# Moving weight-quantization steps from the output projection into query tiles 8 to 11

### What is the reference?

```python
Q = (x @ Wq + bq) * scale; K = (x @ Wk + bk) * scale; V = x @ Wv + bv
Qr = transpose(Q.reshape(B*H, dk, L)); Kr = K.reshape(B*H, dk, L)
w  = softmax(Qr @ Kr)
a  = (w @ transpose(V.reshape(B*H, dv, L))).reshape(B, L, D)
x  = layernorm(x + a @ Wo + bo)
def quantize(W):
    return clip(round(W / (mean(abs(W)) + 1e-5)), -1, 1)
h  = relu(x @ quantize(W1).T + b1)
x  = layernorm(x + h @ quantize(W2).T + b2)
```

### What was edited?

The two steps after each row group of the output projection are no longer emitted; instead the query tiles 8 to 11 emit four steps each in place of two. A block still takes 40 steps, so each block begins with the same step as before. In block 1 the finalize step and the quant steps 65 to 71 now fall in tiles 10 and 11. In block 3 the list ends in tile 4 as before.

```diff
                 wp[("a2dup", qtg)] = (sG, ad)
                 emit_qstep()
                 emit_qstep()
+                if 8 <= qt < 12:
+                    emit_qstep()
+                    emit_qstep()
 
             for tc in range(4):
...
                     deferred_ln.append((emit_ln1_a, emit_ln1_b))
-                emit_qstep()
-                emit_qstep()
 
         while qstate["i"] < len(qsteps):
             emit_qstep()
```

### What does the profiler show before the change?

The page is one execution under the profiler, slowest core; times in us unless marked ns, Lnnn a source line. Parts: engine busy times, 40 slices in busy tenths (PEclk is TensorE's granted clock), DMA queues, the critical chain, the costliest instruction groups (busy, mean ns, idle before and its releaser), DMA issues.

```text
span 3386.0 us, 40735 instructions; the slowest of 8 cores (3376.8 to 3386.0 us)
## 1 busy us (share of the span) xinstructions
PE 2745.7 (81%) x12064; PEld 893.2 (26%) x12064; DVE 914.6 (27%) x1371; ACT 1947.6 (58%) x2307; POOL 153.4 (5%) x282
## 2 busy tenths in 40 slices
PE   0899999837999998248999996177999994899998
PEld 0322222213222222012222221022222221344443
DVE  0212212242122223321333223321321112333433
ACT  0099999800999998003999994006999991000000
POOL 3000000000000000000000000000000000000000
PEclk9899999968999999668999998578999996999999
DMA  8411111134012111342112212250120006721011
GB/s 112 69 30 34 42 45 45 33 103 72 24 44 62 45 33 54 91 76 40 54 61 80 59 59 63 86 78 25 55 63 8 8 8 127 123 76 57 25 50 44
DMA packets 171946, 191.59 MB, mean 57 GB/s; under 512 B 113248, under 2 KB 129632, under 8 KB 171616
## 3 DMA queue, kind: packets, MB, share of 16 engines
q1 hardware_dynamic: 141536, 158.37, 18.7%
q0 software_dynamic: 30208, 30.62, 5.3%
HBM read 125.93 MB, written 37.88 MB: 48 GB/s over the span
## 4 chain that ended last, share of the span: by engine, by line
ACT 47%; PE 22%; issue 11%; DMA 10%; DVE 5%; SPq 2%; ACTq 1%; POOL 1%; DVEq 0%; POOLq 0%
ACT PT L537 46%; PE ps_sb L790 7%; PE ps_pv L736 6%; PE ps_pv L435 4%; DMA Wch<-W 3%; DMA x_bf<-x 2%; SPq L596 1%; PE ps_tr L476 1%; DMA x_tc<-x 1%; ACTq L29 1%; PE ps_pv L550 1%; PE ps_sb L524 1%; DMA Kd<-Qtm 1%; DMA Qd<-Qtm 1%; PE ps_pv L431 1%
## 5 line engine op out<-in xcount | busy, mean ns | idle before, releaser
L537 ACT ACTIVATE PT<-ps_sb 128x1024 bf16<-128x1024 f32 x2048 | 1889.2, 1105 | 84.5 <-PE ps_sb L529 82.8
L550 PE MATMUL ps_pv<-PT,VsT 128*65 128x512 bf16 x2048 | 829.0, 405 | 20.9 <-ACT PT L537 20.8
L524 PE MATMUL ps_sb<-Qd,Kd 64*128 64x512 bf16 x2048 | 758.8, 376 | 77.9 <-ACT PT L537 70.1
L529 PE MATMUL ps_sb<-Qd,Kd 64*128 64x512 bf16 x2048 | 785.5, 389 | 0.0
L555 PE MATMUL ps_pv<-PT,VsT 128*65 128x512 bf16 x2048 | 778.8, 380 | 0.0
L563 DVE RECIPROCAL rec_sb<-ps_pv 1x512 f32<-1x512 f32 x64 | 214.5, 3352 | 833.2 <-PE ps_pv L555 832.6
L524 PEld LDWEIGHTS ps_sb<-Qd,Kd 64*128 64x128 bf16 x2048 | 185.4, 93 | 928.2 <-issue 928.2
L550 PEld LDWEIGHTS ps_pv<-PT,VsT 128*65 128x65 bf16 x2048 | 221.2, 108 | 514.6 <-issue 514.6
L736 PE MATMUL ps_pv<-x1T,WqT 128*128 128x512 bf16 x1024 | 230.6, 389 | 27.3 <-DMA x1T<-x1bfscr 14.4
L827 ACT ACTIVATE uln<-vareps 128x1 f32<-128x1 f32 x16 | 3.2, 203 | 412.4 <-DVE vareps L823 412.4
L555 PEld LDWEIGHTS ps_pv<-PT,VsT 128*65 128x65 bf16 x2048 | 227.8, 111 | 0.0
(11 more groups left out here) (90 smaller groups left out, 1314.7 us busy)
## 6 DMA issues: line engine op xcount, KB each, us to landing
Wch<-W SPq DMA_DIRECT2D x128, 512.0 KB, 3.8
Qd<-Qtm SPq DMA_DIRECT2D x32, 256.0 KB, 6.1
Kd<-Qtm SPq DMA_DIRECT2D x32, 256.0 KB, 6.1
rec_bc<-recscr POOLq DMA_DIRECT2D x64, 128.0 KB, 2.8
x_tc<-x SPq DMA_DIRECT2D x16, 512.0 KB, 4.1
wqt<-qout SPq DMA_DIRECT2D x64, 128.0 KB, 1.7
wq<-qout SPq DMA_DIRECT2D x64, 128.0 KB, 2.1
x1f<-x1scr SPq DMA_DIRECT2D x16, 512.0 KB, 3.9
```

The source lines that it names most:

```text
L524: sch.add(t, lambda e, cc=cc, qt=qt, hh=hh: e.matmul(ps_sb[:, hh:hh + 512], Kd[0:64, cc * 128:cc * 128 + 128], Qd[0:64, qt * 512:qt * 512 ...
L529: ts = sch.add(t, lambda e, cc=cc, qt=qt, hh=hh: e.matmul(ps_sb[:, hh + 512:hh + 1024], Kd[64:128, (cc + 1) * 128:(cc + 1) * 128 + 128], Q ...
L537: ex = sch.add(sc, lambda e, gg=gg: e.activation(PT[:, (gg % 4) * 1024:(gg % 4) * 1024 + 1024], ps_sb[:, (gg % 2) * 1024:(gg % 2) * 1024 + ...
L550: sch.add(t, lambda e, pg=pg, qtg=qtg: e.matmul(ps_pv[qtg % 2][0:65, :], VsT[:, (2 * pg) * 65:(2 * pg) * 65 + 65], PT[:, (pg % 4) * 1024:( ...
```

### How long did it take before?

| | |
|---|---|
| time, median of 3 executions | 3389.72 us |
| the profiled execution | 3387.52 us |
| its span on the slowest core | 3386.0 us |
| TensorE matmul busy | 2745.7 us, 81% |
| ScalarE busy | 1947.6 us, 58% |
| VectorE busy | 914.6 us, 27% |
| exponentials (L537) | 1889.2 us, 2048 of 1105 ns |

### What was predicted before the run?

ScalarE's exponentials were taken to bound attention, VectorE's steps with their loads and stores the output projection. Gain 168 us less price 68 us, net 100, less 5 us for restarts, gave 3295 us, range 3255 to 3340 us.

### Did it help?

Run time went down by 3.1%.

| | before | after |
|---|---|---|
| time, median of 10 executions | 3389.52 us | 3284.56 us |
| ratio, 95% interval | | 0.9688 [0.9677, 0.9699] |
| the profiled execution | 3387.52 us | 3292.3 us |
| its span on the slowest core | 3386.0 us | 3290.7 us |
| VectorE busy | 914.6 us | 914.5 us |

What follows compares the result with a forecast made beforehand.

Steps and rivals of the forecast that it cites:

- The gain: Output projections of the first three blocks: moving the step pairs out saves 28, 70 and 70 us, 168 us in all.
- The price: Attention tiles 8 to 11: lag beyond VectorE's idle time, none in block 0, 20 us block 1, 48 us block 2.
- The 5 us set aside for TensorE restarting after stalls: Attention: a TensorE that stalls and restarts takes 5 us off the net 100 us.
- The way to a slower end: Attention tiles hide nothing, late VectorE delays the reciprocals' round trips: moved steps cost 203 us against 168 gained, about 3425 us.

### Why was the prediction right?

**The main cause, as measured.** The kernel went from 3389.5 to 3284.6 us (0.9688) because steps of the weight quantization no longer stood between the row groups of the output projection. There VectorE executes in program order and waited in each step for a load of 512 KB and, in a thresholding step, two stores through one buffer, while TensorE and ScalarE had little to do (27.3 and 1.3 us busy of 139.4 us in block 2). With the steps taken out of the projection and crowded nowhere, the kernel took 3233.05 us, 157 us less than before, though 18 us of what it gained were lost again behind the last block, where two steps now stood ahead of the weight loads of the feed-forward stage. With only their transfers put back it lost 18 us, so their bytes explain a tenth; with the loads of x freed from the queue behind them, but the steps left in place, it gained only 33 us. What cost the time was VectorE's walk through the steps in order: in the projection of block 2, which became 72 us shorter, 21 us of that were VectorE's own work on the steps and 52 us time in which it was not busy. How much of the remainder each single wait is worth was not measured by a run of its own; the chain of waits shows the loads and stores of the steps one after the other.

**The gain was forecast at 168 us and was 161.** The split was 28, 70 and 70 us for the three projections; the traces have 24.6, 64.1 and 72.4 us. The forecast was right to count less than the full length of the averaging pairs (47 us) in block 0. Taking one price per pair of thresholding steps for both blocks was a little too high in block 1, where a pair took 18.4 us in place of 19.6 (1381.71 to 1400.09 on the chain of waits of the kernel before). Its stores land faster: the page before has a median of 1.7 us for the stores of the first weight matrix (`wqt`) and 2.1 us for those of the second (`wq`), which the projection of block 2 writes.

**The price was forecast at 68 us and was 54.9.** The reasoning held: no price in block 0, where idle time covered two more averaging steps (0.4 us); a lag in block 2 that grows over four tiles and is partly won back in three. Sizes were off. The forecast read the idle time of a thresholding tile from one row, 4.39 us; a four-step tile measured 43.3 to 45.4 us, so 12.5 to 14.6 us over the 30.75 us of a tile in place of 15, and a two-step tile won back 4.4 to 6.2 us in place of 4.4. Block 2 cost 37.9 us in place of 48, block 1 16.2 in place of 20. The forecast also said that TensorE would wait for its buffer once VectorE was over 20 us late: the first wait of block 2, of 4.12 us, came when VectorE was 27.1 us late, so the margin was about 23 us. The three waits of that block took 26.3 us in sum. When the same 40 steps were spread one by one over the even tiles, the price fell to 6.8 us and the kernel took 3237.56 us: it is the excess over a tile's idle time that is paid, not the steps.

**The 5 us set aside for TensorE restarting after stalls** are not to be seen as a term of their own: in the late tiles each reciprocal follows the last rounding by 0.24 us, so VectorE's own cycle set the pace, and TensorE's five waits for it (38.0 us) lie within the 54.9 us. TensorE did lose some time beyond its waits: its granted clock, 1.00, the upper level, in that block's attention before, fell to a mean of 0.83 and 0.68 in the stretches 1916 to 1961 and 1961 to 1986 us, and its last matmul of block 2 ended about 33.5 us late, some 7 us more than the 26.3 us of its waits. But VectorE was later still, with its last reciprocal 4.3 us after that matmul, so these 7 us did not add to the time. Net, 95 us were forecast and the traces have 106: a gain 7 us too high, and a price 13 us and a restart 5 us too high, which partly cancel.

**The way to a slower end**, in which every moved step is paid in full in the attention (203 us against 168 us gained), did not come: 203 us of steps cost 54.9 us.

**What the busy share hid.** VectorE was busy 27% of the span, ScalarE 58%, yet VectorE bounded the projection. Even there, from the last reciprocal of block 2 to VectorE's last instruction of the projection, VectorE was busy 49.67 us of 139.44, TensorE 27.29 us, and the DMA engines 0.27 of the time: no engine was near full, and the chain of waits, not the shares, told what to move. The Trainium skill, in "Perfetto Trace Analysis", section "Identifying the Most-Contended Engine", advises to rank engines by occupancy, TensorE by its share of the peak FLOP rate and its weight loads rather than its matmul time, and to optimize the highest first. Over the whole span the busy times at hand name ScalarE (58%, against 26% for the weight loads), and the measurement decides against it; in the projection alone they name VectorE, though that was busy for only 36% of the stretch. The Trainium skill, in "Perfetto Trace Analysis", section "Optimization Strategy", says that a kernel whose most contended engine changes over time may gain from interleaving its regimes. The runs agree, as the steps whose removal from the projections gave back 161 us cost 6.8 us when spread over the attention.

### What carries over to other kernels?

Side work that an in-order engine does between the steps of a serial stage cost most of its length here, transfers and waits included (161 of some 203 us); put it where another engine sets the pace and this one has idle time, and spread it so that no tile gets more than its idle time. Measure that idle time per tile from the wait ahead of the engine's next fixed instruction, over several tiles, and count the steps' full cycle (here 18 to 20 us per pair of thresholding steps), not their busy time. Look also at the end of the list: two steps behind the last tile held up the next stage's weight loads by 14 us in one run. A stage's gain and its price can be read apart with one recurring instruction as a marker.

### What did the runs show that was not expected?

In the profiled execution of the changed kernel the feed-forward stage took 590.6 us from the last reciprocal to the end of the span, against 577.5 us before, though nothing in it was changed. The chain of waits has groups of 32 matmuls in the last of the four blocks of that stage; one of them before, and then after:

```profile
3354.18 7.01 PE ps_sb L790 x32
```

```profile
3254.34 8.51 PE ps_sb L791 x32
```

Eight such groups at 8.51 in place of 7.01 us are 12 us. The busy times of cores 1 and 3 of this execution, in the form used above:

```profile
3091.00:3191.00 100.00, 95.68 (x427) 41.42 (x425) 38.30 (x54) 1.63 (x8) 0.00 (x0) 0.97 0.17 54
3205.00:3245.00 40.00, 38.89 (x146) 15.07 (x143) 7.10 (x11) 0.41 (x2) 0.00 (x0) 0.81 0.08 27
```

```profile
3091.00:3191.00 100.00, 94.57 (x420) 40.74 (x419) 36.43 (x52) 1.62 (x8) 0.00 (x0) 0.97 0.19 58
3205.00:3245.00 40.00, 38.89 (x178) 16.89 (x176) 11.50 (x16) 0.41 (x2) 0.00 (x0) 1.00 0.08 27
```

On cores 0 and 1 the granted clock fell to 0.81, between the two levels of 1.2 and 2.4 GHz, for the last 85 us or so; TensorE had been busy 95.68 of the 100 us up to 3191. The other six cores, about as busy, stayed at 1.00, the upper level, from 3205 to 3245 us, as did all eight cores at the same place in the profiles of the kernel before and of the four experiments. Cores 2 and 3 had fallen in the same way earlier: from 200 to 240 us, in the first block's attention, they show 0.81 while the other six show 1.00. The longer end is why this execution's span fell by only 95 us where the medians differ by 105.

The Trainium skill, in "TensorE: Matmul & The Clock Gate", section "Seeing it yourself", tells of a peak-current limiter that takes a whole die to 13/16 of the clock, 81.2%, once three of its cores run dense matmuls. The 0.81 agrees. That a whole die takes it at once does not, since cores 2 and 3 of the same die were at 1.00 when cores 0 and 1 fell, and the other way round earlier; and in the other profiles eight cores ran the same dense matmuls at 1.00. What set it off in this one execution stays open.
